# Gate and up products with the weights stationary: a BitNet feed-forward stage on eight cores

## The chip, the cores and the metric

The kernel runs on all 8 NeuronCores of one Trainium2 chip. Every core computes one sequence of the batch with its own copy of the weights; nothing is exchanged between cores. The metric is the device time in microseconds of the slowest core. Engines are named as in the profile: PE (TensorE; PEld is its weight load), DVE (VectorE), ACT (ScalarE), POOL (GpSimd), SP (SyncE, which here only issues DMAs).

## The reference

A post-norm transformer layer: attention with a GELU MLP (stages A, B and C of the kernel), then a BitNet feed-forward part (stage D). The change lies in the latter:

```
def _act_quant(x):                       # per row (token)
    scale = 127.0 / clip(max(abs(x), axis=-1), 1e-05)
    return clip(round(x * scale), -128, 127) / scale
gate = silu(_act_quant(x) @ ternary(w_gate).T)      # 1024 -> 4096
up   = _act_quant(x) @ ternary(w_up).T              # 1024 -> 4096
out  = _act_quant(gate * up) @ ternary(w_down).T    # 4096 -> 1024
x    = layernorm(x + out)
```

x has 2048 tokens of 1024 values on each core. The ternary weights (-1, 0, 1) are held as fp8, the quantised activations as bf16 integers, so a scale per token has to be applied to what comes out of each product.

## The kernel before, in words

The program is written engine by engine, in program order, with semaphores set by hand; nothing reorders it. Stage C quantises the three weight matrices on the side and writes them to DRAM. For stage D, ACT's queue loads gate and up weights (`s_wg8`, `s_wu8`) once the first MLP product is over, and the down weights (`s_wd8`) when the last product of stage C has ended. Then 16 tiles of 128 tokens follow, t = 0 to 15.

**PE** (`d_gate_up`, `d_trh`, `d_down`, `d_trx`). Stationary is a 128x128 block of the transposed tokens, moving are 512 columns of the weights: 8 products over k make 512 of the 4096 gate values of the tile (`p_g`, tokens on the partitions), 8 more the up values (`p_u`), both in two PSUM buffers; 8 such groups (`oc`) make a tile. Down needs the hidden values transposed, so PE turns the quantised ones, 8 blocks of 128 at a time (`transpose8` at L434, `p_trd`), ACT copies them to SBUF (`s_hqt`), and 16 products of 512 columns follow each. The down products of tile t-1 stand behind gate and up of tile t.

**ACT** (L1295) takes silu of `p_g` with the token's scale `s_dcg[:, t]`, a value per partition, and copies the transposed blocks (L1267).

**DVE** (`d_h_of`, `d_scale`, `d_quant`, `d_y`, `d_norm`) multiplies `p_u`, its scale and the silu in one instruction (L1085), takes the largest absolute value of each 1024 (L1090), then the tile's scale (L1096 to L1101), quantises the tile before in two instructions per 1024 values (L1105, L1108), and makes the output row `y` from `p_d` (L1117), its statistics (L1120 to L1123) and, after POOL's power, the normalised row (L1128). POOL stores it.

The last tile of stage C is finished by DVE (`c_evac(15)`, L1033 to L1054) ahead of the first multiplication of stage D.

Of the kernel before, what the change touches and what calls it, by code (L numbers as in the profile page):

```python
# [47 lines left out]
def _host_consts():  # L48
# [4 lines left out]
    for u in range(8):  # L53
# [11 lines left out]
def build_program():  # L65
# [192 lines left out]
    w1_ld = [sem(f"w1_ld{i}") for i in range(8)]; w2_ld = [sem(f"w2_ld{i}") for i in range(4)]  # L258
# [164 lines left out]
    d_uses = [("x", 0), ("x", 1)]  # L423
    for _t in range(1, NT + 1):
        d_uses += [("h", _t - 1, g) for g in range(4)]
        if _t + 1 < NT:
            d_uses.append(("x", _t + 1))
    d_no = {use: i for i, use in enumerate(d_uses)}


    def pe_prog(pe):
# [192 lines left out]
        def d_bank(use):  # L624
            m = d_no[use]
            if m >= 2:
                pe.wait_ge(d_tc, m - 1)
            return p_trd[m % 2]

        def d_trx(t):  # L630
            pe.wait_ge(dq_ld[t % 2], 16 * (t // 2 + 1))
            transpose8(d_bank(("x", t)), s_xq[t % 2]).then_inc(d_tp, 1)

        def c_up(c, ic):
# [7 lines left out]
            if c == 0 and ic % 4 == 0:  # L642
                pe.wait_ge(w1_ld[ic // 4], 16)
# [48 lines left out]
        for c in range(4):  # L692
# [3 lines left out]
            for qs in range(4):  # L696
# [65 lines left out]
        for t in range(NT + 1):
            if t < NT:
                if t:
                    pe.wait_ge(d_tc, d_no[("x", t)] + 1)
                else:
                    pe.wait_ge(d_tc, 1)
                for oc in range(8):
                    if t and oc >= 6:
                        d_trh(t - 1, oc - 6)  # L770
                    d_gate_up(t, oc)
            else:
                d_trh(t - 1, 0)
                d_trh(t - 1, 1)
            if t == 1:
                pe.wait_ge(c_q, 16)
            if t:
                d_down(t - 1, 0)
                d_trh(t - 1, 2)
                d_down(t - 1, 1)  # L780
                d_trh(t - 1, 3)
                d_down(t - 1, 2)
# [872 lines left out]
```

## Time and profile before

| | before |
|---|---|
| time, median of 3 runs | 1791.81 us (1791.8 to 1794.34) |
| the profiled execution: its time | 1791.8 us |
| its span on the slowest core (core 4) | 1790.3 us |
| spans of the eight cores | 1776.5 to 1790.3 us |
| granted clock, mean of the cores | 0.978 to 0.983 |
| first weight load and product of stage D, core 4 | 1071.9 us |
| last product of stage D ends | 1779.4 us |

Stage D is the last 40 per cent of the span. "Busy" of PE counts overlapping products once. A product's own duration (379 ns at 512 columns) holds the time to run out of the array, so the pace of PE is read from starts: the chain of waits gives it, since it counts only the time until the next one begins.

### The profile page before, as it was taken

How to read it: one execution, taken by the hardware profiler on the slowest of the kernel's cores; microseconds unless marked ns; L12 is line 12 of the kernel's file. 1: busy time of each engine (PE TensorE's matmuls, PEld its weight loads, DVE VectorE, ACT ScalarE, POOL GpSimd, SP SyncE). 2: the span in 40 equal slices, each digit the busy share in tenths (PEclk: the TensorE clock that was granted, in tenths of full speed). 3: DMA queues.
4: the chain of work that ended last, by engine and by line, in shares of the span. 5: the costliest groups of instructions: out<-in, count | busy, mean ns of one | idle time of the engine just before them, and what ended most of it. 6: DMA issues, size and time to landing. Idle time of an engine off the chain costs nothing.

```text
span 1790.3 us, 29956 instructions; the slowest of 8 cores (1776.5 to 1790.3 us)
## 1 busy us (share of the span) xinstructions
PE 1654.2 (92%) x10156; PEld 782.5 (44%) x10156; DVE 1048.1 (59%) x1702; ACT 694.4 (39%) x916; POOL 227.2 (13%) x339
## 2 busy tenths in 40 slices
PE   4699978888888999989999998999999999999997
PEld 2344433344444444434444443444444444444443
DVE  5557755666545668778888755344444444444443
ACT  3356646799989232511302202222222222222221
POOL 2000023422212111111222210000000000000000
PEclk9799989999999999999999999999999999999999
DMA  9658786564467588885765674000000000110000
GB/s 192 172 160 252 221 196 166 166 178 168 146 160 191 176 235 302 277 260 177 229 236 197 202 272 147 1 30 30 30 30 30 30 30 31 37 39 31 24 26 35
DMA packets 82166, 246.73 MB, mean 138 GB/s; under 512 B 10713, under 2 KB 27225, under 8 KB 79074
## 3 DMA queue, kind: packets, MB, share of 16 engines
q1 hardware_dynamic: 61874, 163.01, 28.8%
q0 software_dynamic: 14384, 58.73, 12.9%
q10 hardware_dynamic: 5760, 23.07, 3.9%
q8 instruction: 86, 1.41, 0.3%
q14 instruction: 62, 0.51, 0.1%
HBM read 216.44 MB, written 53.50 MB: 151 GB/s over the span
## 4 chain that ended last, share of the span: by engine, by line
PE 59%; DVE 16%; DMA 11%; issue 7%; ACT 4%; SPq 1%; DVEq 1%; POOL 1%; ACTq 0%; POOLq 0%
PE p_d L754 12%; PE p_g L741 12%; PE p_u L741 12%; PE p_h L648 4%; ACT b_pt L1209 4%; PE p_mlp L718 4%; PE p_ac L555 3%; PE p_st L528 3%; DMA c_wst<-wgt 2%; PE p_trd L434 2%; PE p_hj L460 2%; DMA c_wst<-wut 2%; DVE c_wst L1022 2%; DVE c_wst L1023 2%; PE p_hj L478 2%
## 5 line engine op out<-in xcount | busy, mean ns | idle before, releaser
L1209 ACT ACTIVATE b_pt<-p_st,a_bneg 128x1024 bf16<-128x1024 f32 (+1 forms) x288 | 286.6, 1073 | 50.2 <-PE p_st L528 47.7
L1085 DVE SCALAR_TENSOR_TENSOR d_h<-p_u,g_dcu,d_sg 128x512 f32<-128x512 f32 x128 | 95.8, 749 | 326.4 <-PE p_u L741 325.8
L741 PE MATMUL p_g<-d_wg,d_xqt 128*128 128x512 fp8e4 x1024 | 243.5, 381 | 5.7 <-DVE d_h L1085 4.4
L741 PE MATMUL p_u<-d_wu,d_xqt 128*128 128x512 fp8e4 x1024 | 241.9, 379 | 0.0
L754 PE MATMUL p_d<-d_wd,d_hqt 128*128 128x512 fp8e4 x1024 | 231.1, 379 | 0.9 <-ACT d_hqt L1267 0.9
L718 PE MATMUL p_mlp<-c_w2b,c_h1t 128*128 128x512 bf16 x1024 | 229.4, 385 | 0.0
L648 PE MATMUL p_h<-c_xn2t,c_w1b 128*128 128x512 bf16 x1024 | 223.9, 379 | 0.2
L1295 ACT ACTIVATE d_sg<-p_g,g_dcg 128x512 f32<-128x512 f32 x128 | 88.0, 687 | 315.0 <-PE p_g L741 315.0
L1241 ACT ACTIVATE c_h1t<-p_h,c_cols 128x512 bf16<-128x512 f32 x128 | 87.9, 687 | 279.3 <-PE p_h L648 275.2
L718 PEld LDWEIGHTS p_mlp<-c_w2b,c_h1t 128*128 128x128 bf16 x1024 | 101.7, 99 | 125.4 <-issue 8.5
L741 PEld LDWEIGHTS p_u<-d_wu,d_xqt 128*128 128x128 bf16 x1024 | 100.3, 98 | 121.1 <-issue 0.5
L648 PEld LDWEIGHTS p_h<-c_xn2t,c_w1b 128*128 128x128 bf16 x1024 | 99.8, 98 | 119.7 <-issue 0.8
L741 PEld LDWEIGHTS p_g<-d_wg,d_xqt 128*128 128x128 bf16 x1024 | 99.1, 98 | 120.6 <-issue 8.0
L754 PEld LDWEIGHTS p_d<-d_wd,d_hqt 128*128 128x128 bf16 x1024 | 98.1, 98 | 110.8 <-issue 1.1
L555 PE MATMUL p_ac<-a_KV,b_pt 128*128 128x65 bf16 x2176 | 123.0, 196 | 15.6 <-DVE b_an L906 12.8
L1267 ACT ACTIVATE d_hqt<-p_trd 128x1024 bf16<-128x1024 bf16 x64 | 65.4, 1024 | 171.4 <-PE p_trd L434 171.4
L528 PE MATMUL p_st<-b_qt,a_KV 64*128 64x512 bf16 (+3 forms) x640 | 110.9, 356 | 21.7 <-ACT b_pt L1209 17.9
L460 PE MATMUL p_hj<-a_xnt,a_wqkv 128*128 128x512 bf16 x512 | 122.6, 396 | 8.1 <-ACT a_xnt L1162 4.5
L555 PEld LDWEIGHTS p_ac<-a_KV,b_pt 128*128 128x128 bf16 x2176 | 85.2, 98 | 81.3 <-issue 81.3
L1545 POOL TENSOR_TENSOR b_pt<-b_pt,a_mask 128x256 bf16<-128x256 bf16 (+1 forms) x96 | 83.2, 869 | 194.2 <-ACT b_pt L1209 190.4
L844 DVE SCALAR_TENSOR_TENSOR a_tr<-p_hj,c_cols,a_cs 128x1024 f32<-128x1024 f32 x64 | 79.9, 1281 | 26.0 <-PE p_hj L460 18.9
L1593 POOL TENSOR_TENSOR g_mv<-g_mv,g_negh 128x1 f32<-128x1 f32 x16 | 9.0, 563 | 643.8 <-DVE g_mv L1123 643.8
(146 smaller groups left out, 1727.5 us busy)
## 6 DMA issues: line engine op xcount, KB each, us to landing
a_wst<-wgt SPq DMA_DIRECT2D x32, 512.0 KB, 5.2
a_wst<-wut SPq DMA_DIRECT2D x32, 512.0 KB, 5.8
c_wst<-wgt SPq DMA_DIRECT2D x32, 512.0 KB, 6.6
c_wst<-wut SPq DMA_DIRECT2D x32, 512.0 KB, 5.2
c_wst<-wdt SPq DMA_DIRECT2D x32, 512.0 KB, 5.1
scr_w<-c_wq POOLq DMA_DIRECT2D x96, 128.0 KB, 4.9
c_wmc<-wdt ACTq DMA_DIRECT2D x20, 512.0 KB, 7.2
b_xt<-x SPq DMA_DIRECT2D x16, 512.0 KB, 4.9
```

Of the source, the lines that this page charges most:

```text
L460: mm = pe.matmul(p[:], s_wqkv[:, w0:w0 + 128], s_xnt[c % 2][:, k * 512:(k + 1) * 512], start=(k == 0), stop=(k == 7), skip_group_check=True)
L528: mm = pe.matmul(p[:, s0:s0 + 512 - q0], s_kv[side * 64:(side + 1) * 64, hp * KVW + kt * 128:hp * KVW + (kt + 1) * 128], s_qt[side * 64:(s ...
L555: mm = pe.matmul(p_ac[side][:, qb * 128:qb * 128 + 65], s_pt[n % 4][:, s0:s0 + 128], s_kv[:, v0:v0 + 65], start=(kt == 0 and qb == 0), sto ...
L648: mm = pe.matmul(p_h[n % 4][:], s_w1b[:, w0:w0 + 128], s_xn2t[:].rearrange("p (q k n) -> p q k n", q=4, k=8)[:, :, k, :], start=(k == 0), ...
L718: mm = pe.matmul(p_mlp[t % 2][:, h2 * 512:(h2 + 1) * 512], s_h1t[:, ic * 512 + qs * 128:ic * 512 + (qs + 1) * 128], s_w2b[:, ic * DM + h2 ...
L741: mm = pe.matmul(p[n % 2][:], s_xqt[t % 2][:, k * 128:(k + 1) * 128], w8[:, k * INNER + oc * 512:k * INNER + (oc + 1) * 512], start=(k == ...
L754: mm = pe.matmul(p_d[:, h2 * 512:(h2 + 1) * 512], s_hqt[t % 2][:, k * 128:(k + 1) * 128], s_wd8[:, k * DM + h2 * 512:k * DM + (h2 + 1) * 512],
L1085: v.scalar_tensor_tensor(h[:, oc * 512:(oc + 1) * 512], p_u[n % 2][:], s_dcu[:, t:t + 1], s_sg[n % 2][:], ALU.mult, ALU.mult).then_inc(d_h, 1)
L1209: a.activation(s_pt[n % 4][:].rearrange("p (s q) -> p s q", s=2)[:, :, lo:512], p_st[n % 2][:].rearrange("p (s q) -> p s q", s=2)[:, :, lo ...
L1241: a.activation(s_h1t[:, ic * 512:(ic + 1) * 512], p_h[n % 4][:], AF.Gelu, bias=s_b1c[:, ic:ic + 1]).then_inc(c_gel, 1)
L1295: a.activation(s_sg[n % 2][:], p_g[n % 2][:], AF.Silu, scale=s_dcg[:, t:t + 1]).then_inc(d_s, 1)
L1545: g.tensor_mul(pt[:, :, cols], pt[:, :, cols], s_mask[:, 0:w].unsqueeze(1).to_broadcast([128, 2, w])).then_inc(b_mk, 1)
```

## The change

Stage D works on 8 blocks c of 256 tokens instead of 16 tiles of 128.

- Gate and up (`d_gate_up(c, i)`, 16 pairs i per block): the fp8 weights, 128x128, are stationary and 256 tokens move, so hidden values come out with the hidden index on the partitions. Each PSUM buffer takes two halves of 8 products. The transposes of hidden values on PE and their copies on ACT are gone; the down product reads what DVE quantises (`s_hqt`).
- Scales per token now lie along the columns. They are spread over the partitions by an fp32 product of ones with a diagonal matrix (`d_diag` on DVE, `d_row` on PE, `d_ev_row` on ACT), once per block for the gate scale ("D") and once for the quantising scale ("F").
- DVE multiplies `p_g` by that row in PSUM (`d_scale_g`) ahead of ACT's silu, and then `p_u` by the silu (`d_mul_u`). ACT writes absolute values (`d_abs`), DVE keeps a running maximum (`d_max_of`), PE transposes it in fp32 (`d_max`), and DVE makes the scale (`d_scale_h`).
- Quantising (`d_quant(c, g)`, 8 groups of 1024 columns) has three instructions instead of two.
- `d_down` works in four quarters q of 32 products (token tile q // 2, output half q % 2) with a PSUM buffer each in turn, and `d_y` takes half a row at a time.
- The last evacuation of stage C is cut in three and lies inside block 0, at pairs 1, 3 and 5. The first two token transposes lie in the last tile of stage C.

```diff
+        def d_row(row):                                    # PE
+            i = d_rno[row]
+            pe.wait_ge(d_dg, i + 1)
...
+            pe.matmul(p_rw[:, 256:512], s_onesf[:], s_dia[:], start=True, stop=True,
+                      skip_group_check=True).then_inc(d_rm, 1)
...
+            for tt in range(2):                            # d_max(c)
+                ts = slice(tt * 128, (tt + 1) * 128)
+                mm = pe.matmul(p_rw[:, ts], s_mx[:, ts], s_identd[:], start=True, stop=True,
+                               skip_group_check=True)
+            mm.then_inc(d_mt, 1)
...
-        def d_gate_up(t, oc):
...
-                    mm = pe.matmul(p[n % 2][:], s_xqt[t % 2][:, k * 128:(k + 1) * 128],
-                                   w8[:, k * INNER + oc * 512:k * INNER + (oc + 1) * 512],
-                                   start=(k == 0), stop=(k == 7), skip_group_check=True)
+        def d_gate_up(c, i):
+            n = NPR * c + i
...
+            for p, w8, ld, done, free in ((p_g, s_wg8, g8_ld, d_g, d_s), (p_u, s_wu8, u8_ld, d_u, d_h)):
+                if n >= 2:
+                    pe.wait_ge(free, n - 1)
...
+                for half in range(2):
+                    for k in range(8):
+                        w0 = k * INNER + (2 * i + half) * 128
+                        mm = pe.matmul(p[n % 2][:, half * 256:(half + 1) * 256], w8[:, w0:w0 + 128],
+                                       s_xqt[c % 2][:, k * 256:(k + 1) * 256],
+                                       start=(k == 0), stop=(k == 7), skip_group_check=True)
...
+        def d_quant(c, g):                                 # DVE
...
+            chained(v.tensor_mul(hs.rearrange("p (a n) -> p a n", a=4), hs.rearrange("p (a n) -> p a n", a=4),
+                                 s_fr[:].unsqueeze(1).to_broadcast([128, 4, 256])))
+            chained(v.tensor_scalar(hs, hs, MAGIC, None, ALU.add))
...
+        for c in range(NCH):                               # DVE
+            for i in range(NPR):
+                d_scale_g(c, i)
+                if c == 1:
+                    if i == 0:
+                        d_scale_h(0)
+                    if i % 2 == 0:
+                        d_quant(0, i // 2)
+                elif c:
+                    if i == 0:
+                        d_y(c - 2, 3)
+                    if i in (2, 5, 8, 11):
+                        d_quant(c - 1, 4 + (i - 2) // 3)
+                    if i == 3:
+                        d_norm(2 * c - 3)
+                d_mul_u(c, i)
+                if i:
+                    d_max_of(c, i - 1)
+                if c == 0 and i in (1, 3, 5):
+                    (c_evac_sum, c_evac_max, c_evac_quant)[i // 2](15)
...
+            d_max_of(c, NPR - 1)
+            if c:
+                d_scale_h(c)
+                d_y(c - 1, 0)
+                d_quant(c, 0)
...
```

Three places in the order of instructions. First PE at the end of a tile before: the last gate and up group, and the down products of the tile before with two transpose groups among them.

```order
L741 MATMUL p_u<-d_wu,d_xqt 128x512 x8
L754 MATMUL p_d<-d_wd,d_hqt 128x512 [waits d_tc,e_y]
L754 MATMUL p_d<-d_wd,d_hqt 128x512 x15
L434 MATMUL p_trd<-c_ident,d_hq 128x128 [waits d_q,d_tc]
L434 MATMUL p_trd<-c_ident,d_hq 128x128 x7
L754 MATMUL p_d<-d_wd,d_hqt 128x512 [waits d_tc]
L754 MATMUL p_d<-d_wd,d_hqt 128x512 x15
```

The same in the change, at the end of pair 15 of a block: `d_dia` is the diagonal, `d_mx` the running maximum, `p_rw` their PSUM bank.

```order
L781 MATMUL p_d<-d_wd,d_hqt 128x512 [waits d_q]
L781 MATMUL p_d<-d_wd,d_hqt 128x512 x3
L656 MATMUL p_rw<-d_identd,d_mx 128x128 [waits d_mx,d_rc]
L656 MATMUL p_rw<-d_identd,d_mx 128x128
L781 MATMUL p_d<-d_wd,d_hqt 128x512 [waits d_q]
L781 MATMUL p_d<-d_wd,d_hqt 128x512 x3
L781 MATMUL p_d<-d_wd,d_hqt 128x512 [waits e_y]
L781 MATMUL p_d<-d_wd,d_hqt 128x512 x15
L645 MATMUL p_rw<-d_dia,c_onesf 128x256 [waits d_dg,d_rc]
L781 MATMUL p_d<-d_wd,d_hqt 128x512 x16
```

No transpose is left; the fp32 products of the maximum and of the scale row stand in their place, and wait for DVE.

Second, DVE in the change at the start of block 1, pair 0 (before, this place holds one multiplication, L1085, and one quantising group of two instructions).

```order
L1136 TENSOR_TENSOR p_g<-p_g,d_dcr 128x512 [waits d_rc,d_g]
L1161 TENSOR_REDUCE g_tiny<-p_rw 128x2 [waits d_mt]
L1163 TENSOR_TENSOR g_tiny<-g_tiny,g_dcu 128x2 [waits dve_chain]
...
L1123 TENSOR_SCALAR d_dia<-c_ident,g_tiny 128x128 [waits dve_chain,d_rm]
L1124 TENSOR_SCALAR d_dia<-c_ident,g_tiny 128x128
L1176 TENSOR_TENSOR d_h<-d_h,d_fr 128x1024 [waits dve_chain,d_ab,d_rc]
L1178 TENSOR_SCALAR d_h<-d_h 128x1024 [waits dve_chain]
L1181 TENSOR_SCALAR d_hqt<-d_h 128x1024 [waits dve_chain]
L1145 TENSOR_TENSOR d_h<-p_u,d_sg 128x512 [waits d_u,d_s,d_q]
```

The whole scale of block 0 and its first quantising now stand between the two multiplications of one pair.

Third, DVE in the change after the last quarter of `d_down(6)`: half a row of `y`, and the first of the four quantising groups of block 7 that the down products of block 7 wait for (`d_norm(13)` follows it, then the other three).

```order
L1192 SCALAR_TENSOR_TENSOR d_y<-p_d,g_cbd,d_x2t 128x512 [waits d_dn]
L1195 BN_STATS g_bn<-d_y 128x6 [waits e_y]
L1197 BN_AGGR g_mv<-g_bn 128x2 [waits dve_chain]
L1198 TENSOR_SCALAR g_mv<-g_mv 128x1 [waits dve_chain]
L1176 TENSOR_TENSOR d_h<-d_h,d_fr 128x1024
L1178 TENSOR_SCALAR d_h<-d_h 128x1024 [waits dve_chain]
L1181 TENSOR_SCALAR d_hqt<-d_h 128x1024 [waits dve_chain]
L1203 TENSOR_SCALAR d_y<-d_y,g_mv 128x1024 [waits e_r]
```

These groups stand behind the wait for the last down product of block 6.

## Rows read from the trace of the kernel before

**Rows 1.** A stretch of one tile: busy us (instructions), clock, DMA share, GB/s.

```profile
core 4: us, PE busy (x) PEld busy (x) DVE busy (x) ACT busy (x) POOL busy (x), PEclk, DMA share, GB/s
1354.91:1398.58 43.67, 43.67 (x233) 21.01 (x232) 20.43 (x31) 10.62 (x13) 1.14 (x2) 1.00 0.09 31
```

**Rows 2.** The chain of waits, same stretch: start us, us, what.

```profile
1387.33 1.73 PE p_g L741 x8
...
1390.78 0.45 PE p_trd L434 x8
```

**Rows 3.** The timeline of a tile: start us, us, engine, line, operation [idle before].

```profile
1401.20 0.15 DVE L1097 TENSOR_SCALAR g_tiny<-g_tiny 128x1 f32<-128x1 f32 x1
1401.46 0.21 DVE L1098 TENSOR_SCALAR g_cbd<-g_tiny,g_wcol 128x1 f32<-128x1 f32 x1
...
1415.30 1.89 PE L741 MATMUL p_u<-d_wu,d_xqt 128*128 128x512 fp8e4 x8
...
1417.36 0.75 DVE L1085 SCALAR_TENSOR_TENSOR d_h<-p_u,g_dcu,d_sg 128x512 f32<-128x512 f32 x1 [15.36 <-PE p_u L741]
1418.03 0.74 DVE L1105 TENSOR_SCALAR d_h<-d_h,g_tiny 128x1024 f32<-128x1024 f32 x1
...
1418.95 0.69 DVE L1108 TENSOR_SCALAR d_hq<-d_h 128x1024 bf16<-128x1024 f32 x1 [0.17 <-DVE d_h L1105]
```

**Rows 4.** Groups by line and form: busy us, mean ns of one, idle before.

```profile
L918 DVE TENSOR_TENSOR b_x<-p_mi,b_xt 128x512 f32<-128x512 f32 x28 | 19.3, 690 | 39.7 <-PE p_mi L598 37.6 <-DVEq L969 2.2
L941 DVE TENSOR_TENSOR b_xt<-b_xt,b_x 128x1024 f32<-128x1024 f32 x16 | 19.5, 1218 | 1.7 <-DVEq L969 1.5
L1051 DVE TENSOR_SCALAR p_mlp<-c_x,g_tiny 128x1024 f32<-128x1024 f32 x16 | 20.6, 1287 | 1.7
L1054 DVE TENSOR_SCALAR c_xqc<-p_mlp 128x1024 bf16<-128x1024 f32 x16 | 19.6, 1225 | 2.7 <-DVE p_mlp L1051 2.6
L1295 ACT ACTIVATE d_sg<-p_g,g_dcg 128x512 f32<-128x512 f32 x128 | 88.0, 687 | 315.0 <-PE p_g L741 315.0
L1224 ACT ACTIVATE c_wmc<-c_wmc 128x1024 f32<-128x1024 f32 x20 | 21.1, 1053 | 35.5 <-DMA c_wmc<-wdt 35.5
L741 PEld LDWEIGHTS p_u<-d_wu,d_xqt 128*128 128x128 bf16 x1024 | 100.3, 98 | 121.1 <-issue 0.5
```

**Rows 5.** The timeline around the one fp32 product of the GELU part's start.

```profile
587.02 0.41 PEld L682 LDWEIGHTS p_ac<-c_wac,c_onesf 128*128 128x128 f32 x2
587.23 0.28 PE L682 MATMUL p_ac<-c_wac,c_onesf 128*128 128x2 f32 x2
587.37 1.46 PE L648 MATMUL p_h<-c_xn2t,c_w1b 128*128 128x512 bf16 x6
```

**Rows 6.** The timeline at the start of stage D.

```profile
1071.88 1.61 PEld L741 LDWEIGHTS p_g<-d_wg,d_xqt 128*128 128x128 bf16 x8
1072.10 1.89 PE L741 MATMUL p_g<-d_wg,d_xqt 128*128 128x512 fp8e4 x8
1072.34 2.97 ACTq L1278 DMA_DIRECT2D d_wd<-scr_w  x4
1072.44 1.22 DVE L1033 TENSOR_TENSOR c_x<-c_x,p_mlp 128x1024 f32<-128x1024 f32 x1 [8.77 <-PE p_mlp L718]
...
1081.16 1.23 DVE L1054 TENSOR_SCALAR c_xqc<-p_mlp 128x1024 bf16<-128x1024 f32 x1 [0.18 <-DVE p_mlp L1051]
...
1083.53 3.52 PE L741 MATMUL p_g<-d_wg,d_xqt 128*128 128x512 fp8e4 x8 [4.36 <-DVE d_h L1085]
...
1107.86 1.89 PE L741 MATMUL p_g<-d_wg,d_xqt 128*128 128x512 fp8e4 x8 [1.38 <-ACT d_xqt L1267]
```

**Rows 7.** The chain of waits over the last 11 us.

```profile
1772.45 6.92 PE p_d L754 x32
...
1779.60 1.30 DVE d_y L1117
...
1780.99 0.69 DVE g_bn L1120
1781.69 0.60 DVE g_bn L1121
```

More of the change, by code:

```diff
@@ L420, in build_program @@
     assert next(_w, None) is None
[L423 to L428, printed above, removed]
+    NCH, NPR = 8, 16
+    d_rows = [("D", 0), ("D", 1)]
+    for _c in range(NCH):
+        d_rows.append(("F", _c))
+        if _c + 2 < NCH:
+            d_rows.append(("D", _c + 2))
+    d_rno = {row: i for i, row in enumerate(d_rows)}
     def pe_prog(pe):
@@ new lines, in d_down @@
+        def d_down(c, q, lo, hi):
+            m, tt, h2 = 4 * c + q, q // 2, q % 2
+            if lo == 0 and m >= 2:
+                pe.wait_ge(e_y, m - 1)
+            for j in range(lo, hi):
+                if q == 0 and j % 4 == 0:
+                    pe.wait_ge(d_q, 8 * c + j // 4 + 1)
+                if m == 0 and j == 0:
+                    pe.wait_ge(d8_ld, 64)
+                mm = pe.matmul(p_d[m % 2][:], s_hqt[c % 2][:, j * 256 + tt * 128:j * 256 + (tt + 1) * 128],
+                               s_wd8[:, j * DM + h2 * 512:j * DM + (h2 + 1) * 512],
+                               start=(j == 0), stop=(j == 31), skip_group_check=True)
+            if hi == 32:
@@ L759, in d_down @@
                 mm.then_inc(d_dn, 1)
         pe.wait_ge(c_q, 15)
[L762 to L775, printed above, removed]
[L776 to L786 removed]
+        d_row(("D", 0))
@@ new lines, in pe_prog @@
+        for c in range(NCH + 1):
+            if c < NCH:
+                for i in range(NPR):
+                    d_gate_up(c, i)
+                    if c + 1 < NCH and i in (5, 9):
+                        d_x(2 * c + 2 + (i - 5) // 4)
+                    if c + 1 < NCH and i == 12:
+                        d_row(("D", c + 1))
+                    if c == 1 and i == 0:
+                        d_max(0)
+                    if c == 1 and i == 1:
+                        d_row(("F", 0))
+            if c == 1:
+                pe.wait_ge(c_q, 16)
+            if c:
+                for q in range(4):
+                    if c < NCH and q < 2:
+                        cut = (28, 16)[q]
+                        d_down(c - 1, q, 0, cut)
+                        if q:
+                            d_row(("F", c))
+                        else:
+                            d_max(c)
+                        d_down(c - 1, q, cut, 32)
+                    else:
+                        d_down(c - 1, q, 0, 32)
@@ new lines, in d_mul_u, with d_max_of @@
+            v.tensor_mul(s_h[:, i * 512:(i + 1) * 512], p_u[n % 2][:], s_sg[n % 2][:]).then_inc(d_h, 1)
+        def d_max_of(c, i):
+            n = NPR * c + i
+            v.wait_ge(d_ab, n + 1)
+            if i == 0 and c:
+                v.wait_ge(d_mt, c)
+            chained(v.tensor_max(s_mx[:], s_ab[:], s_ab[:] if i == 0 else s_mx[:]))
+            mx_at[n] = dv.n
+            if i == NPR - 1:
+                v.tensor_max(s_mx[:, 0:256], s_mx[:, 0:256], s_mx[:, 256:512]).then_inc(d_mx, 1)
@@ L1483, in sp_prog @@
         sp.wait_ge(xq_st, 16 * 12)
-        d_load_xq(0)
-        d_load_xq(1)
+        sp.dma_start(out=s_identd[:], in_=identd_in).then_inc(c_xt, 16)
+        for t in range(4):
+            d_load_xq(t)
         sp.wait_ge(c_w2, 16)
```

325 lines of the change are left out of this document (177 added, 148 removed).

## The prediction

> **What bounds the kernel now.** I read the busy time by stretches first. In stage D, over any whole tile, PE is busy 43.67 of 43.67 us at a granted clock of 1.00, DVE 20.4, ACT 10.6 [rows 1]. So PE is the bound and DVE is free half of the time.  The chain of waits then gives PE's pace, and the reader should see that nothing but PE stands in it: 8 products of 512 columns take 1.73 us (216 ns each, 3.45 us for 16), 8 transposes of 128 columns 0.45 us (56 ns each), each with a 128x128 weight load of its own that is wholly covered [rows 2]. A tile is 192 x 0.2158 + 5 x 0.45 = 43.7 us. The whole stage in PE's own work is 3072 x 0.2158 = 662.9 us and 79 groups of transposes, 35.4 us, in all 698.3. From the first gate load at 1071.9 [rows 6] to the end of the last down product at 1779.4 [rows 7] it takes 707.5 us, so 9.2 us are stalls: 4.4 us while DVE finishes stage C, then 8 products at half pace (3.4 instead of 1.7 us), 1.4 us for the second tile's tokens [rows 6], and small ones.
>
> **PE's work in the change.** Gate and up are 4096 products of 256 columns. The trace has no such row at a steady pace; the rows on both sides are 56 ns at 128 and 215.8 ns at 512, and on the straight line between them 256 costs 109.2 ns (53.2 ns per 128 columns and 2.6 ns for each product). That is 447.3 us. Down is unchanged, 1024 x 0.2158 = 221.0. The tokens' transposes inside the stage are 14 x 0.45 = 6.3 us; the 64 groups of hidden transposes, 28.8 us, are gone. Of that gain 2048 x 2.6 ns = 5.3 us goes into the added products, and more into what follows.
>
> The fp32 products are new: 16 rows of 256 columns, and 8 times two of 128 for the maximum. The nearest row is an fp32 product of 2 columns: it shows as two loads and two matmuls, and takes 0.14 us of PE's time from its start to the next product's (587.23 to 587.37) [rows 5]. Lower bound for a row product: two passes at the pace of 256 columns, 0.14 + 0.22 = 0.36 us; upper: each of the two at four times that pace, 0.14 + 0.87 = 1.0. I take 0.55: each of the two passes at half the pace, 0.14 + 2 x 0.21. For the maximum the loads of about 0.2 us each count, since 128 columns don't cover them: 4 x 0.2 = 0.8 us per block, bounds 0.5 and 1.2. Sum 16 x 0.55 + 8 x 0.8 = 15.2 us (bounds 9.8 and 25.6). The Trainium skill (FP8 and Floating Point Precision, TensorE Precision Notes) says that a true fp32 product makes four passes through the array; the trace shows two matmul records, and an estimate of four passes at 256 columns is 4 x 0.107 = 0.43 us over the fixed part, which over all 16 rows is 9.1 us where I have 8.8.
>
> PE's work is then 447.3 + 221.0 + 6.3 + 15.2 = 689.8 us, 8.5 less than before.
>
> **What DVE does to it.** DVE's instructions, from rows: a two-tensor operation of 512 from PSUM 0.69 us, of 1024 in SBUF 1.22; writing PSUM costs 0.06 more per instruction (1.287 against 1.225) [rows 4]. An instruction that waits for nothing starts 0.08 before the last one's end, one that waits for its predecessor 0.1 to 0.18 after it; DVE sees a PE result 0.33 us after the last issue (1415.30 + 8 x 0.216 = 1417.03, and 1417.36) [rows 3], and a signal between DVE and ACT I take at 0.11. ACT's silu is 0.69, its absolute value of 512 half of a 1.05 row plus its fixed part, 0.65 to 0.69 [rows 4]. A pair i of the new order, with DVE behind, costs: scale 0.75, wait for the silu 0.11 + 0.69 + 0.11, multiply 0.61, maximum 0.69 + 0.11, in all 3.07 us. With a quantising group in it the group lies over the silu: 0.67 + (1.22 + 0.11 + 0.74 + 0.18 + 0.61 = 2.87) + 0.61 + 0.80 = 4.95 us. PE needs 32 x 0.1092 = 3.49 us per pair. PE stalls when DVE is later than the PSUM buffers allow: counted from the end of gate product n, gate n+2 starts after 1.75 + 3.49 = 5.24 us, and an unhindered silu has ended after 1.99, so that 3.3 us are left; up n+2 starts after 6.99, the multiplication has ended after 2.88, and 4.1 are left.
>
> Steady blocks, c = 2 to 7: by pair 11 DVE has lost 4 x 1.88 us on groups and 0.9 on the norm and won 12 x 0.42, a lag of 3.4 us at its peak, just inside the buffers. In the last four pairs and under the down products it recovers. Stall: none.
>
> Block 0: DVE starts 1.4 us late, since the row of the gate scale is copied by ACT only behind its down-weight DMAs (1072.34 + 2.97) [rows 6], and holds the three pieces of the stage C evacuation, 3.2 + 3.2 + 2.7 us. 1.4 + 9.1 - 6 x 0.42 - 0.45 = 7.5, less 4.1: 3.4 us stall.
>
> Block 1 has all eight groups in its even pairs. Pair 0, counted from the end of its gate product: up 1.75, maximum on PE 0.8, seen at 2.9; scale 2.0 (a reduce of 0.4, six tiny ones at 0.26 from start to start [rows 3]) and diagonal 0.7, 5.6; PE reaches the row product only after pair 1, at 6.0, ACT has copied it at 7.4; group 10.3, multiply 11.0. The up product of pair 2 would start at 8.3: 2.7 us stall, buffers used up. From here each surplus is a stall: 7 x 4.95 + 8 x 3.07 = 59.2 us on DVE against 15 x 3.49 + 1.45 = 53.8 on PE (two groups of token transposes and a row product in it): 5.4 us. The maximum, wanted after 28 down products (6.0 us), is ready at about 8.0: 2.0. Together 10.1 us.
>
> End: the down products of block 7 wait for groups 4 to 7, which stand behind the last quarter of block 6: 2.4 us for `y`, then groups at 5.3, 9.2 (with the norm), 12.1, 14.9, and the last four products of quarter 0 start at 15.0 instead of 6.0: 9.2 us with the odd tenths. PE then works in pieces of 0.86 us with gaps of 2 to 3 us; before, an idle of 4.4 us was followed by 8 products at half pace, 1.6 us lost [rows 6]. I take 2.5 us here.
>
> Stalls 3.4 + 10.1 + 9.2 + 2.5 = 25.2 us, where before had 9.2: +16.0. The tail behind the last product is shorter, `y` of 512 instead of 1024 columns and one statistics instruction less [rows 7]: -0.5 - 0.6 = -1.1. Eight more transposes in stage C: +0.5.
>
> **Sum.** -8.5 + 16.0 - 1.1 + 0.5 = +6.9 us. The profiled execution took 1791.8, which is the median of the runs too: 1798.7 us.
>
> What is costed at nothing: the silu and ACT's new absolute values, 25 us of work in a block of 86, hidden unless DVE waits for them (that wait is in the 3.07); the identity's DMA of 64 KB ahead of the first tokens on SP, perhaps 0.5 us of stage C if it is not covered; the gate and up loads, landed before stage D as now.
>
> **Rivals.**
> (a) DVE keeps up and the change pays. If a quantising pair on DVE costs 4.0 us and not 4.95, the groups of block 1 fit PE's 6.98 us per two pairs, and its 5.4 us and most of block 0's stall go, with the 2.0 of the maximum: 1798.7 - 10 = 1788; with the fp32 products at their lower bound (-5.4) 1783. For it: DVE is idle more than half of each tile now. Against: the instructions' rows are firm within 0.1 us. This ends faster; it decides from 4.6 us a pair with cheap fp32 products. 0.17.
> (b) DVE bounds every block. If each of the three new operations of a pair takes 0.2 us more (PSUM read and write at once is in no row), a pair behind costs 3.67, more than PE's 3.49; a block then loses 16 x 0.18 + 4 x 1.88 + 0.9 - 3.5 = 7.8 us, six of them 47: about 1845. The rows speak against: PSUM costs 0.06. 0.08.
> (c) PE's pace falls: fp8 as the stationary operand is in no row. A bf16 load lasts 98 ns as recorded [rows 4] and is covered at 56 ns spacing [rows 2]. Were a quarter of it exposed at every product, 4096 x 0.025 = +100 us: about 1900; it decides from 109 ns per product. The rows, 56 ns with a bf16 load each, speak against. 0.06. The Trainium skill (TensorE: Matmul & The Clock Gate, Back-to-back issue gap) gives about 81 ns for sustained pairs of load and product at 128 columns, where the trace has 56; by its 25 ns more the same 100 us would come out.
> (d) It nets out: fp32 products near their lower bound and block 1 as costed: 1793 to 1795. 0.17.
>
> **How the numbers follow.** My case, slower by 4 to 25 us, has 0.52. A measurement of this kernel tells about 0.2 per cent, 3.6 us, from no change: below 1788.2 is faster, above 1795.4 slower. Faster is (a), 0.17; same (d), 0.17; slower the rest, 0.66. The low end takes half of (a), 1785; the high end takes the fp32 upper bound (+10.4), later signals and longer chains on DVE (+6) and reaches into (b): 1822.
>
> **What would show it.** Gate and up matmuls spaced 109 ns; a steady block of 86.3 us; PE idle waiting for `d_s` and `d_h` in block 1 by about 10 us and hardly after; the down products of block 7 waiting for `d_hqt` about 9 us; DVE scale in PSUM near 0.75 us. It is wrong if the pace of 256 columns is not 109 ns, if fp32 row products take over 1 us, or if steady blocks show PE waiting for DVE.

## The result, and the profile after

| | before | changed |
|---|---|---|
| median of 5 runs each | 1794.3 us | 1803.8 us |
| ratio to before, 95% interval | | 1.0053, 1.0033 to 1.0072 |
| profiled execution: its time, its span | 1791.8, 1790.3 us | 1807.5, 1806.0 us |
| stage C, median of 8 cores | 485.7 us | 492.2 us |
| stage D and tail, median of 8 cores | 718.3 us | 720.8 us |

Stage C is counted from the first up-projection to the first gate product, stage D and tail from there to the end of the span; both rows come from one profiled execution of each kernel. One of the five executions on each side ran in a slower state of the chip, with a lower granted clock on one die, and the ratio leaves it out. The change made the kernel 0.53% slower, and the table holds the surprise: of the 9 us that the two rows add up to, only 2.5 were lost in the stage that the diff rewrites. 6.5 were lost in stage C.

Stage D first. Busy time by stretches of the changed kernel on its slowest core, in the columns of [rows 1]: block 0, block 1, a steady block, and everything from block 7's first pair to the last product.

```profile
core 6: us, PE busy (x) PEld busy (x) DVE busy (x) ACT busy (x) POOL busy (x), PEclk, DMA share, GB/s
1083.75:1144.93 61.18, 57.75 (x533) 51.33 (x532) 38.39 (x61) 22.80 (x36) 1.69 (x3) 1.00 0.29 109
1144.93:1244.21 99.28, 91.74 (x671) 65.77 (x669) 73.99 (x118) 23.11 (x38) 2.40 (x2) 0.97 0.05 17
1329.93:1415.65 85.72, 85.72 (x665) 64.75 (x664) 62.36 (x98) 22.23 (x36) 3.53 (x4) 1.00 0.09 32
1672.83:1796.33 123.50, 117.56 (x775) 76.55 (x773) 80.79 (x123) 20.02 (x33) 7.05 (x8) 0.94 0.08 31
```

A steady block is PE's alone, 85.72 of 85.72 us, and the five of each of the eight cores all take 85.72; blocks 0, 1 and the end are not. The chain of waits inside the steady block has PE's paces (start in us, duration until the next step in us, what):

```profile
1351.06 0.45 PE p_trd L443 x8
1351.50 1.75 PE p_g L767 x16
1353.25 1.75 PE p_u L767 x16
...
1376.40 0.43 PE p_rw L645 x2
...
1387.32 6.04 PE p_d L781 x28
1393.36 0.45 PE p_rw L656 x4
```

16 products of 256 columns take 1.75 us, 109.2 ns each, with the fp8 weights stationary; a row product in fp32 takes 0.43 us and the maximum's two products 0.45 together. 32 x 1.747 + 128 x 0.2158 + 2 x 0.45 + 2 x 0.43 + 0.45 = 85.7, the block.

The groups by line, which answer to [rows 4] (busy us, mean ns of one, idle before):

```profile
L1136 DVE TENSOR_TENSOR p_g<-p_g,d_dcr 128x512 f32<-128x512 f32 x128 | 89.5, 699 | 37.0 <-DVE d_mx L1153 16.8 <-PE p_g L767 10.9 <-ACT d_dcr L1378 7.2
L1145 DVE TENSOR_TENSOR d_h<-p_u,d_sg 128x512 f32<-128x512 f32 x128 | 88.3, 690 | 83.1 <-ACT d_sg L1406 71.3 <-PE p_u L767 10.5
L1176 DVE TENSOR_TENSOR d_h<-d_h,d_fr 128x1024 f32<-128x1024 f32 x64 | 77.9, 1218 | 9.9 <-ACT d_fr L1378 8.7 <-DVE g_bn L1195 0.5
L1395 ACT ACTIVATE d_ab<-d_h 128x512 f32<-128x512 f32 x128 | 80.6, 630 | 245.2 <-DVE d_mx L1153 226.9 <-DVE d_h L1145 18.3
L1406 ACT ACTIVATE d_sg<-p_g 128x512 f32<-128x512 f32 x128 | 76.5, 597 | 168.9 <-DVE p_g L1136 168.5
L767 PEld LDWEIGHTS p_u<-d_xqt,d_wu 128*128 128x128 fp8e4 x2048 | 200.2, 98 | 28.5 <-issue 5.3
```

Of DVE's 83.1 us of idle ahead of the multiplication, 71.3 are the wait for the silu, as in the cost of a pair. At the end, the timeline shows the down products of block 7 in pieces behind the quantising groups (start, us, engine, line, operation [idle before]):

```profile
1758.20 0.75 DVE L1192 SCALAR_TENSOR_TENSOR d_y<-p_d,g_cbd,d_x2t 128x512 f32<-128x512 f32 x1
...
1760.23 1.22 DVE L1176 TENSOR_TENSOR d_h<-d_h,d_fr 128x1024 f32<-128x1024 f32 x1
...
1762.96 0.81 DVE L1203 TENSOR_SCALAR d_y<-d_y,g_mv 128x1024 f32<-128x1024 f32 x1
1763.19 1.80 PE L781 MATMUL p_d<-d_wd,d_hqt 128*128 128x512 fp8e4 x4 [2.35 <-DVE d_hqt L1181]
...
1766.85 1.86 PE L781 MATMUL p_d<-d_wd,d_hqt 128*128 128x512 fp8e4 x4 [1.85 <-DVE d_hqt L1181]
...
1769.58 1.87 PE L781 MATMUL p_d<-d_wd,d_hqt 128*128 128x512 fp8e4 x4 [0.87 <-DVE d_hqt L1181]
...
1772.31 24.02 PE L781 MATMUL p_d<-d_wd,d_hqt 128*128 128x512 fp8e4 x100 [0.87 <-DVE d_hqt L1181]
```

The last 100 products take 24.0 us where 21.7 is their time at full clock. PE runs at 1.2 GHz at their start, behind the idle pieces; from 1777 us on the granted clock is 1.00 again (columns of [rows 1]):

```profile
1772.31:1777.00 4.69, 4.69 (x12) 1.66 (x13) 1.45 (x2) 0.00 (x0) 0.00 (x0) 0.51 0.00 0
```

Now stage C. PE's timeline at the up-projection of column 24 (c = 0; 8 products per column) has a wait that the kernel before has on no core, and this one on every core, 2.9 to 5.0 us. The kernel before, core 4, where column 24 starts at 643.5, and then the changed one, core 6; the last line gives the clock behind the wait, in the columns of [rows 1]:

```profile
638.32 19.16 PE L648 MATMUL p_h<-c_xn2t,c_w1b 128*128 128x512 bf16 x88
```

```profile
642.10 5.34 PE L674 MATMUL p_h<-c_xn2t,c_w1b 128*128 128x512 bf16 x24
...
652.01 16.18 PE L674 MATMUL p_h<-c_xn2t,c_w1b 128*128 128x512 bf16 x62 [4.57 <-DMA c_w1b<-w]
...
652.01:655.00 2.99, 2.99 (x8) 1.07 (x9) 2.70 (x4) 0.00 (x0) 0.00 (x0) 0.50 0.33 37
```

At full clock 62 such products take 13.5 us; they took 16.2, so half clock (granted 0.50) adds 2.6 to the 4.6. Taken together in this way, core by core, wait and half clock cost 4.7 to 7.7 us, 5.5 on the median core, of the 6.5 that stage C lost. The cause stands in a hunk of the diff that the excerpt above doesn't show. The kernel had a semaphore for each of the 8 loads of `s_w1b`; the changed one merges the last two:

```diff
-                pe.wait_ge(w1_ld[ic // 4], 16)
+                pe.wait_ge(w1_ld[min(ic // 4, 6)], 16 if ic < 24 else 32)
...
-            g.dma_start(out=s_w1b[:, cs], in_=w1_in[:, cs]).then_inc(w1_ld[i], 16)
+            g.dma_start(out=s_w1b[:, cs], in_=w1_in[:, cs]).then_inc(w1_ld[min(i, 6)], 16)
```

Column 24 reads what load 6 brings, and now waits for load 7 too. The excerpt leaves out the list of the semaphores, one shorter.

### The profile page after: what moved, and what is told of

It is laid out like the page before. It is cut to its first block, busy times and chain, and to the rows that moved or that the text cites. A ratio compares the mean times of both kernels' runs of the same rounds, so it can differ in the third digit from the quotient of the medians.

```text
span 1806.0 us, 34145 instructions; the slowest of 8 cores (1783.2 to 1806.0 us)
## 1 busy us (share of the span) xinstructions
PE 1639.2 (91%) x11655; PEld 964.2 (53%) x11756; DVE 1220.7 (68%) x1990; ACT 702.3 (39%) x996; POOL 238.9 (13%) x339
## 3 DMA queue, kind: packets, MB, share of 16 engines
q0 software_dynamic: 14384, 58.73, 13.5%
## 4 chain that ended last, share of the span: by engine, by line
PE 55%; DVE 19%; DMA 12%; issue 8%; ACT 4%; SPq 1%; DVEq 1%; POOL 1%; ACTq 0%; another core or an unknown queue 0%; POOLq 0%
PE p_d L781 11%; PE p_g L767 11%; PE p_u L767 10%; PE p_mlp L744 5%; PE p_h L674 5%; ACT b_pt L1310 3%; PE p_ac L564 2%; PE p_st L537 2%; PE p_hj L469 2%; DMA c_wst<-wut 2%; DVE c_wst L1050 2%; DMA c_wst<-wgt 2%; DVE c_wst L1051 2%; PE p_hj L487 2%; DMA scr_b<-a_bhml 1%
## 5 line engine op out<-in xcount | busy, mean ns | idle before, releaser
L767 PE MATMUL p_g<-d_xqt,d_wg 128*128 128x256 bf16 x2048 | 245.7, 273 | 4.5 <-ACT d_sg L1406 4.5
L767 PE MATMUL p_u<-d_xqt,d_wu 128*128 128x256 bf16 x2048 | 244.9, 273 | 4.1 <-DVE d_h L1145 4.0
L674 PE MATMUL p_h<-c_xn2t,c_w1b 128*128 128x512 bf16 x1024 | 228.2, 384 | 5.7 <-DMA c_w1b<-w 4.6
L744 PE MATMUL p_mlp<-c_w2b,c_h1t 128*128 128x512 bf16 x1005 | 225.5, 383 | 1.0
L767 PEld LDWEIGHTS p_g<-d_xqt,d_wg 128*128 128x128 fp8e4 x2048 | 200.0, 98 | 32.0 <-issue 6.2
L767 PEld LDWEIGHTS p_u<-d_xqt,d_wu 128*128 128x128 fp8e4 x2048 | 200.2, 98 | 28.5 <-issue 5.3
L1395 ACT ACTIVATE d_ab<-d_h 128x512 f32<-128x512 f32 x128 | 80.6, 630 | 245.2 <-DVE d_mx L1153 226.9
L1145 DVE TENSOR_TENSOR d_h<-p_u,d_sg 128x512 f32<-128x512 f32 x128 | 88.3, 690 | 83.1 <-ACT d_sg L1406 71.3
L1406 ACT ACTIVATE d_sg<-p_g 128x512 f32<-128x512 f32 x128 | 76.5, 597 | 168.9 <-DVE p_g L1136 168.5
L564 PE MATMUL p_ac<-a_KV,b_pt 128*128 128x65 bf16 x2176 | 122.9, 196 | 16.2 <-DVE b_an L934 13.2
L1136 DVE TENSOR_TENSOR p_g<-p_g,d_dcr 128x512 f32<-128x512 f32 x128 | 89.5, 699 | 37.0 <-DVE d_mx L1153 16.8
L1659 POOL TENSOR_TENSOR b_pt<-b_pt,a_mask 128x256 bf16<-128x256 bf16 (+1 forms) x96 | 83.1, 868 | 193.7 <-ACT b_pt L1310 189.9
```

The source lines that it names most:

```text
L564: mm = pe.matmul(p_ac[side][:, qb * 128:qb * 128 + 65], s_pt[n % 4][:, s0:s0 + 128], s_kv[:, v0:v0 + 65], start=(kt == 0 and qb == 0), sto ...
L674: mm = pe.matmul(p_h[n % 4][:], s_w1b[:, w0:w0 + 128], s_xn2t[:].rearrange("p (q k n) -> p q k n", q=4, k=8)[:, :, k, :], start=(k == 0), ...
L744: mm = pe.matmul(p_mlp[t % 2][:, h2 * 512:(h2 + 1) * 512], s_h1t[:, ic * 512 + qs * 128:ic * 512 + (qs + 1) * 128], s_w2b[:, ic * DM + h2 ...
L767: mm = pe.matmul(p[n % 2][:, half * 256:(half + 1) * 256], w8[:, w0:w0 + 128], s_xqt[c % 2][:, k * 256:(k + 1) * 256], start=(k == 0), sto ...
L1136: v.tensor_mul(two(p_g[n % 2]), two(p_g[n % 2]), s_dcr[c % 2][:].unsqueeze(1).to_broadcast([128, 2, 256])).then_inc(d_gs, 1)
L1145: v.tensor_mul(s_h[:, i * 512:(i + 1) * 512], p_u[n % 2][:], s_sg[n % 2][:]).then_inc(d_h, 1)
```

## Experiments

All ratios are to the kernel before, timed on the same chip in the same set; stages are medians of the 8 cores in one profiled run.

**1. Load 7 on a count of its own, all else as changed.**

```diff
-                pe.wait_ge(w1_ld[min(ic // 4, 6)], 16 if ic < 24 else 32)
+                pe.wait_ge(*((w1_ld[ic // 4], 16) if ic < 28 else (wo_ld, 32)))
...
-            g.dma_start(out=s_w1b[:, cs], in_=w1_in[:, cs]).then_inc(w1_ld[min(i, 6)], 16)
+            g.dma_start(out=s_w1b[:, cs], in_=w1_in[:, cs]).then_inc(w1_ld[i] if i < 7 else wo_ld, 16)
```

> The changed kernel with one thing undone: W1 load 7 counts on a semaphore of its own again (the one of the attention output's weights, long done by then), so that the up-projection of column 24 waits for load 6 alone and that of column 28 for load 7. Theory A (the merged count is what stage C lost): the wait of 3 to 5 us on the W1 load at column 24 is gone on every core, stage C is 4 to 6 us shorter, and the kernel takes 1798 to 1800 us, 1.002 to 1.003 of the kernel before. Rival B (load 7 lands so late that column 28 waits for it anyway, or the time comes back at the column's Gelu): the wait moves to column 28 and at most 1 us is won, 1.0045 to 1.0055 of the kernel before. Rival C (the longer stage C has another cause, such as traffic or clock): the wait goes, stage C stays at 492 us.

Measured: 1.0013 (1.0002 to 1.0025), a little below the expected range. Stage C 486.2 us, 6.0 less; stage D and tail 722.2, 1.4 more with the same code (the part on the prediction says why). The wait is gone on every core. PE of core 2, which goes through column 24 and column 28 without a wait:

```profile
640.45 19.16 PE L674 MATMUL p_h<-c_xn2t,c_w1b 128*128 128x512 bf16 x88
659.66 0.38 PE L733 MATMUL p_mlp<-c_b2r,c_one 128*128 128x512 bf16 x1
```

Theory A. By the waits of the changed kernel, load 7 lands 3 to 5 us after column 24's turn, and column 28's turn is 32 x 0.216 = 6.9 us behind it, so its own wait would never have been seen.

**2. The kernel before with that one hunk.** The edit is the diff shown above.

> The kernel before with one thing of the change alone: W1 loads 6 and 7 count on one semaphore, and the up-projection of column 24 waits for both. Theory A (the merged count is what stage C lost): a wait of 3 to 5 us on the W1 load at column 24 on every core, stage C some 4 to 6 us longer, and the kernel 1.002 to 1.0035 of the kernel before (1798 to 1800 us). Rival B (the cores wait there only because something else of the change makes load 7 late): below 1 us of wait and 1.000 to 1.0005.

Measured: 1.0024 (1.0010 to 1.0038), stage C 489.4 us (+3.7), stage D 718.5 (unchanged), and the wait on every core, 2.5 to 5.0 us. On core 3:

```profile
642.47 5.34 PE L648 MATMUL p_h<-c_xn2t,c_w1b 128*128 128x512 bf16 x24
651.25 15.46 PE L648 MATMUL p_h<-c_xn2t,c_w1b 128*128 128x512 bf16 x64 [3.43 <-DMA c_w1b<-w]
```

From both sides: the merged count costs 3.7 us of stage C added to the kernel before and 6.0 taken from the changed one, and nothing of the new stage D is needed for it. Wait and half clock, counted core by core as above, cost 4.4 to 8.0 us here, 4.7 on the median core. The stage medians also move by a few us from one execution to the next: in the six profiled runs with the merged count stage C takes 487.5 to 492.2 us, in the four without it 484.8 to 486.2.

**3. The end in another order.**

```diff
-                d_norm(2 * c - 2)
+                if c < NCH - 1:
+                    d_norm(2 * c - 2)
...
-        d_y(NCH - 2, 3)
         for g in range(4, 8):
             d_quant(NCH - 1, g)
-            if g == 4:
-                d_norm(2 * NCH - 3)
+        d_norm(2 * NCH - 4)
+        d_y(NCH - 2, 3)
+        d_norm(2 * NCH - 3)
```

> The changed kernel with VectorE's last work in another order: the quantising groups 4 to 7 of block 7 stand ahead of the two norms of block 6 and of its last residual add (the first down product of block 7 needs neither). Theory A (the 9.1 us by which the last down products are late is VectorE's queue: 8 groups of 2.6 us with y, statistics and norms between them): about 0.75 + 0.7 + 0.2 + 0.8 + 0.8 = 3.2 us leave the chain ahead of the last group, so the last down product of block 7 starts 3 us earlier and the kernel takes 1.0034 to 1.0042 of the kernel before, some 3 us less than the changed kernel. Rival B (the late products are set by the latency from group to group, which no order changes): within 1 us of the changed kernel. Rival C: the residual add that is now late holds the second down product's bank, and half of it comes back.

Measured: 1.0046 (1.0024 to 1.0068), too wide to tell from the changed kernel. The trace tells: from block 7's first pair to the last product 119.9 us instead of 123.5 on core 6, stage D and tail 718.8. That is 2.0 less than in the changed kernel's own run and 3.4 less than in experiment 1, which is the fairer comparison: in both, blocks 0 and 1 take some 160.4 us on five cores, in the changed kernel's own run on one (the part on the prediction says why). The groups now follow each other every 2.73 us and nothing stands between them:

```profile
1757.75 1.02 PE L781 MATMUL p_d<-d_wd,d_hqt 128*128 128x512 fp8e4 x4 [1.71 <-DVE d_hqt L1181]
...
1760.48 1.86 PE L781 MATMUL p_d<-d_wd,d_hqt 128*128 128x512 fp8e4 x4 [1.71 <-DVE d_hqt L1181]
```

**4. One operation less on DVE.** The multiplication of `d_quant` is left out in all blocks, so the output is not the reference's:

```diff
-            chained(v.tensor_mul(hs.rearrange("p (a n) -> p a n", a=4), hs.rearrange("p (a n) -> p a n", a=4),
-                                 s_fr[:].unsqueeze(1).to_broadcast([128, 4, 256])))
```

> Leaves out work: the first of the three operations of a quantising group (the multiplication by the factor row, 1.22 us on VectorE, 64 of them) is left out of the changed kernel, so its output is not the reference's. It measures what VectorE's load costs in stage D. Theory A (the stalls of stage D are VectorE's queue in blocks 0 to 1 and at the end, and the steady blocks are bound by TensorE): the steady blocks stay at 86.3 us, block 1 loses 5.4 us of its 12 us of stall since a pair with a quantising group takes 3.7 instead of 4.95 us, the end loses 5 to 7 of 11.5 us; 10 to 12 us less than the changed kernel, 0.9985 to 0.9997 of the kernel before. Rival B (the stalls are the latency from engine to engine): 2 us or less is won. Rival C (VectorE bounds every block): some 9.8 us a block are won, 60 us and more.

Measured: 0.9951 (0.9938 to 0.9965), stage D and tail 703.4 us, 17.4 less than changed. By stretches, core 5 (blocks 0 and 1, a steady block, the end):

```profile
1078.04:1228.23 150.19, 144.70 (x1202) 116.57 (x1200) 98.46 (x167) 45.90 (x74) 3.56 (x5) 1.00 0.15 56
1313.95:1399.68 85.73, 85.73 (x666) 64.74 (x665) 52.76 (x90) 22.45 (x36) 3.00 (x4) 1.00 0.09 32
1656.85:1772.30 115.45, 112.82 (x775) 75.66 (x773) 65.70 (x110) 20.02 (x33) 5.98 (x8) 1.00 0.09 33
```

The steady block doesn't notice 10 us less of DVE. Blocks 0 and 1 take 9 to 10 us less (149.6 to 150.2, changed: 158.7 to 160.5), the end 8. The mechanism is theory A's; its size, 10 to 12 us, was too small. In block 1 it counted the surplus of the quantising pairs alone, 5.4 us; the wait for the maximum (2.0 us) is gone too, and the stall at pair 2 is halved, 2.66 to 1.33. At the end the clock has a part, 1.00 on this core instead of 0.94. In blocks 0 and 1 it has next to none: cores 4 and 5 of the changed kernel had 1.00 there too and took 158.9 and 158.7.

**5. The quantising groups in one go instead of spread.**

```diff
-                    if i in (2, 5, 8, 11):
-                        d_quant(c - 1, 4 + (i - 2) // 3)
+                    if i == 2:
+                        for g in range(4, 8):
+                            d_quant(c - 1, g)
```

> The changed kernel with one part undone, the spreading: from block 2 on, the four quantising groups left over from the block ahead run in one go at pair 2 instead of at pairs 2, 5, 8 and 11. The same work in another place. Theory A (gate and up have two banks of lead and no more, so what counts is VectorE's longest stretch between two pairs, not its busy share): 10.4 us in one go, less the 5.2 us that TensorE has in hand (the pair after and one gate), plus the multiplication behind it: 5 to 7 us of stall in each of 6 blocks, a steady block 91 to 93 us instead of 85.7, the kernel 30 to 42 us slower than the changed one, 1.022 to 1.029 of the kernel before. Rival B (VectorE is busy 73% of a block and has 23 us in hand, so the place doesn't matter): within 2 us of the changed kernel.

Measured: 1.0297 (1.0263 to 1.0332); blocks of 92.6 to 94.2 us, stage D and tail 766.4, 45.6 more for the same work, and above the 30 to 42 expected. On core 0, PE's wait behind the four groups, and its half clock (such a row takes 1.91 us at full clock; the last line, in the columns of [rows 1], has the granted clock, 0.50):

```profile
1259.61 0.68 DVE L1145 TENSOR_TENSOR d_h<-p_u,d_sg 128x512 f32<-128x512 f32 x1
...
1260.44 3.24 PE L767 MATMUL p_u<-d_xqt,d_wu 128*128 128x256 bf16 x16 [5.49 <-DVE d_h L1145]
```

```profile
1260.44:1262.00 1.56, 1.56 (x8) 1.13 (x9) 1.39 (x3) 0.72 (x2) 0.00 (x0) 0.50 0.00 0
```

Each of these blocks, on every core, has this one idle of 5.49 us, within the 5 to 7 expected; half clock behind it makes 7 to 8.5 us of it, and that is the miss.

**6. Absolute values on DVE.** ACT's are left out, and DVE takes them ahead of the maximum:

```diff
+            v.scalar_tensor_tensor(s_ab[:], hs, -1.0, hs, ALU.mult, ALU.max).then_inc(d_ab, 1)
+            v.wait_ge(d_ab, n + 1)
...
-            a.activation(s_ab[:], s_h[:, i * 512:(i + 1) * 512], AF.Abs).then_inc(d_ab, 1)
```

> The changed kernel with one part undone: the absolute values of h are taken on VectorE (one operation of 512 columns, max of h and minus h, 0.75 us by the nearest row, 128 of them) instead of on ScalarE. VectorE's busy time rises by 12 us a block, from 63 to 75 of 85.7. Theory A (in the 56 us of gate and up VectorE has next to nothing in hand, though it has in the down products): a pair takes 3.8 us without and 5.7 with a quantising group against TensorE's 3.49; 12 pairs by 3.8 and 4 by 5.7 are 68.7 against 55.9 us, so 9 to 12 us of stall in every block: 70 to 95 us slower than the changed kernel, 1.045 to 1.058 of the kernel before. Rival B (the busy share decides, 75 is below 85.7): 0 to 8 us slower, in blocks 0, 1 and at the end alone. Rival C: VectorE fills the wait for the SiLU with the absolute value of the pair before, since it stands there idle for 0.6 us, and only half of theory A's stall shows.

Measured: 1.0612 (1.0560 to 1.0663), stage D and tail 820.4 us, 99.6 more, somewhat above theory A's 70 to 95. A steady block, core 4:

```profile
1363.99:1462.17 98.18, 89.09 (x666) 64.37 (x665) 73.46 (x114) 12.04 (x20) 3.53 (x4) 0.98 0.08 28
```

DVE is busy 73.5 of 98.2 us, and still every block has 11 to 13 us of stall. From scale to scale a pair takes 3.87 us, with a quantising group 5.60, where PE needs 3.49; the waits for ACT inside a pair are not in DVE's busy time, and what it has in hand under the down products comes too late for the 16 pairs:

```profile
1387.15 0.70 DVE L1136 TENSOR_TENSOR p_g<-p_g,d_dcr 128x512 f32<-128x512 f32 x1 [0.17 <-DVE d_mx L1156]
...
1392.75 0.70 DVE L1136 TENSOR_TENSOR p_g<-p_g,d_dcr 128x512 f32<-128x512 f32 x1 [0.17 <-DVE d_mx L1156]
...
1396.62 0.70 DVE L1136 TENSOR_TENSOR p_g<-p_g,d_dcr 128x512 f32<-128x512 f32 x1 [0.17 <-DVE d_mx L1156]
```

Rival B, which reads the busy share, is refuted by this run and the last, and so is rival C of this one, by which half of the stall would show.

**7. Both mends (1 and 3).**

> The changed kernel with both mends at once: W1 load 7 on a count of its own, and the last quantising groups ahead of the norms and the residual add of block 6. Theory A (the two losses lie in different stages and add): stage C 486 us, the last block 3.4 us shorter than in the changed kernel, 8 to 9 us less than it, so 0.9995 to 1.0005 of the kernel before: level with it. Rival B (the slowest core is set by something else, and half of the gain shows): 1.0015 to 1.0025.

Measured: 0.9994 (0.9976 to 1.0012). Stage C 485.1, stage D and tail 718.8: level with before. The two gains add, as theory A has it.

**8. Both mends, and ScalarE does the last subtraction** of block 7's groups and of groups 1 to 7 of block 0; these seven groups also move one pair ahead.

```diff
+                qs_at[c, g] = dv.n          # in d_quant, and return
...
-                    if i % 2 == 0:
-                        d_quant(0, i // 2)
+                    if i == 0 or (i % 2 and i < 15):
+                        d_quant(0, (i + 1) // 2)
...
+        def d_sub(c, g):
+            a.wait_ge(dv.sem, qs_at[c, g])
...
+            a.activation(s_hqt[c % 2][:, g * 1024:(g + 1) * 1024], s_h[:, g * 1024:(g + 1) * 1024],
+                         AF.Copy, bias=-MAGIC).then_inc(d_q, 1)
```

> Both mends, and ScalarE does the last of the three operations of a quantising group (the subtraction, 0.69 us on VectorE) for block 7 and for groups 1 to 7 of block 0, which are quantised a pair earlier so that the buffer of h is free in time. Theory A (VectorE's queue is what blocks 0 and 1 and the end wait for): a pair with a quantising group takes 4.25 instead of 4.95 us in block 1 (5 us less of stall), and the last groups follow each other by 1.9 instead of 2.6 us (4 us less at the end); stage D 7 to 9 us below the run with both mends, 0.9950 to 0.9965 of the kernel before, faster than both kernels. Rival B (the subtraction on ScalarE holds up the SiLUs and absolute values behind it, 1.0 us each, and its handover of some 0.3 us each eats the rest): within 2 us of the run with both mends.

Measured: 0.9953 (0.9932 to 0.9974): by half a per cent faster than the kernel before, and so than the changed one (1.0053). Stage D and tail 708.4 us, 10.4 less than in 7, where 7 to 9 were expected. The last groups of block 7 follow each other by 2.13 us (1.9 expected), here on core 6:

```profile
1745.68 1.02 PE L781 MATMUL p_d<-d_wd,d_hqt 128*128 128x512 fp8e4 x4 [0.39 <-ACT d_hqt L1405]
...
1747.81 1.02 PE L781 MATMUL p_d<-d_wd,d_hqt 128*128 128x512 fp8e4 x4 [1.11 <-ACT d_hqt L1405]
...
1749.94 2.32 PE L781 MATMUL p_d<-d_wd,d_hqt 128*128 128x512 fp8e4 x10 [1.11 <-ACT d_hqt L1405]
```

From block 7's first pair to the last product it takes 115.3 us, and blocks 0 and 1 take 154.8. What the move by one pair gave in block 1, apart from the subtraction, was not measured by itself.

## Why the prediction was right in its sum and wrong in two terms

Predicted was +6.9 us on 1791.8; measured +9.5 by the medians, inside the range, and slower as forecast. The sum hides two errors of opposite sign, a wait that was not costed and fp32 products that were costed too high; that they left only 2.6 us between forecast and result is luck.

- **Stage C, the failed step.** "Eight more transposes in stage C: +0.5" was all that the prediction charged there, where +6.5 came. The merged semaphore of the W1 loads was not costed at all: a wait was added and nobody asked who stands in front of it. Experiments 1 and 2 show its 3.7 to 6.0 us. Without it stage C is within 1 us of before (486.2, 485.1 and 484.8 in experiments 1, 7 and 8, 485.7 before); the +0.5 is too small to be seen in these.
- **PE's work, 4.7 us too high.** The pace of 256 columns was right to the decimal (109.2 ns). The fp32 products were mis-sized: 0.43 us a row instead of 0.55 and 0.45 a maximum instead of 0.8, so 16 x 0.43 + 8 x 0.45 = 10.5 us instead of 15.2. Half pace for a pass and exposed loads were guesses, and the row of 2 columns [rows 5] was too far away to carry them. The trace shows four times the pace of the plain product, with no fixed part: 4 x 0.109 = 0.44 for the row, 2 x 4 x 0.056 = 0.45 for the maximum. The Trainium skill (FP8 and Floating Point Precision, TensorE Precision Notes) says that true fp32 makes four passes, and the trace agrees. PE's work fell by 13.2 us, not 8.5, and a steady block takes 85.7 us, not 86.3.
- **DVE's chain.** A pair behind costs 3.08 us from scale to scale, forecast 3.07:

```profile
1346.92 0.70 DVE L1136 TENSOR_TENSOR p_g<-p_g,d_dcr 128x512 f32<-128x512 f32 x1 [0.17 <-DVE d_mx L1153]
...
1350.00 0.70 DVE L1136 TENSOR_TENSOR p_g<-p_g,d_dcr 128x512 f32<-128x512 f32 x1 [0.17 <-DVE d_mx L1153]
```

  The parts were off both ways and cancelled: the scale in PSUM took 0.70 instead of 0.75 and the silu 0.60 instead of 0.69, while the handovers from DVE to ACT and back took 0.15 and 0.16 instead of 0.11 each, and the next scale starts 0.86 behind the maximum's start instead of 0.80. A pair with a quantising group costs 5.0 us in block 1 (scales at 1160.65 and 1165.65), forecast 4.95.
- **Stalls.** PE's work by the paces above is 143.9 us for blocks 0 and 1 together and 112.2 for the last stretch. They took 158.9 and 123.1 on core 4, 160.5 and 123.5 on core 6: stalls of 14.8 to 16.6 over the eight cores and about 11, in all 26 to 28, where 25.2 was forecast (13.5 and 11.7). Steady blocks have none, as forecast. The single waits stand where the prediction put them. On core 4, block 0 has idles of 1.75 and 1.66 us (3.4 forecast), the up product of pair 2 of block 1 waits 2.65 (2.7), the maximum 1.98 (2.0). That DVE's queue causes them was argued; experiments 3, 4, 5, 6 and 8 show it. One and the same code gives 158.7 to 160.5 us for blocks 0 and 1 on different cores of one run. Two things make the difference. Block 0 has 0.9 us more of idle at pair 4 on cores 0 and 3; and behind the wait for the maximum core 6 alone falls to half clock, so that these 9 products take 3.8 us instead of 2.1:

```profile
1219.99 0.68 PE L656 MATMUL p_rw<-d_identd,d_mx 128*128 128x128 f32 x4 [1.98 <-DVE d_mx L1156]
1220.51 3.79 PE L781 MATMUL p_d<-d_wd,d_hqt 128*128 128x512 fp8e4 x9
```

  In experiments 1, 3 and 7 five cores have this second loss, which is why stage D of experiment 1 is 1.4 us longer with the same code. Half clock behind the stall at pair 2, which five cores of the changed kernel have, costs nothing: cores 1 and 2 with it take as long as core 5 without, since PE waits for DVE again a few pairs on.
- **Stage D in all**: -13.2 + 26.4 - 9.2 - 1.3 = +2.7 us, with the stalls of the median core and the tail as measured, where the medians show +2.5 (718.3 to 720.8); forecast was -8.5 + 16.0 - 1.1 = +6.4. Experiment 1, the same stage D in another run, has 722.2, so that its cost is 2.5 to 4 us.
- **Rivals.** (c), PE's pace with fp8 stationary: the loads last 98 ns as before and are covered, 109.2 ns stand. The Trainium skill (TensorE: Matmul & The Clock Gate, Back-to-back issue gap) has 81 ns for load and product at 128 columns; this trace has 0.45 us for 8, 56 ns, and what hung on it is refuted here. (b), DVE bounding every block, did not come, as a pair costs 3.08 us against PE's 3.49; but its mechanism is real: 0.79 us more a pair (experiment 6) was enough for 11 to 13 us a block. (a) did not come either, since a quantising pair costs 5.0 us and not below 4.6, nor did (d); experiments 7 and 8 show how little was missing.

## What to carry to other kernels

Read every wait of a diff, also far from its subject: a semaphore shared by two transfers makes the first reader wait for the second transfer, and here that cost as much as the whole rewritten stage or more, 3.7 to 6.0 us against 2.5 to 4. Where PE runs ahead of another engine by two buffers, what counts is that engine's time per buffer and its longest stretch between two, not its busy share (experiments 5 and 6): VectorE's 62 us of work per block cost nothing in one order and 7 to 8 us in another, and 73 us made it the bound of a block whose TensorE work is 86. Stalls at the first and the last block are not averaged away by steady ones; look there for work that can wait (norms, a residual add) or move to an engine that is idle.

## What the runs showed of the hardware

- An idle of PE is followed, on some cores, by products at half their pace, at a granted clock of 0.50: 62 products in 16.2 instead of 13.5 us after 4.6 us, 16 in 3.24 instead of 1.91 after 5.5. These two stalls cost 58 and 24% more than their idle time. Behind the same idle of 2.0 us core 6 lost 1.7 us in this way, and the other seven cores nothing.
- ScalarE's silu of 512 columns from PSUM takes 597 ns with no scale operand (the changed kernel) and 687 with one per partition (before, [rows 4]).
- ScalarE's subtraction of 1024 columns, fp32 to bf16, takes 1.06 us (experiment 8), where VectorE needs 0.69 (L1181); it paid all the same, as ScalarE was idle.
